# Fetched rows in two runs of 512 bytes, and the bias and the raw tile's steps moved within the turn

### What is the reference?

```python
h = jax.nn.relu(x @ w1 + b1)
msg = ew[:, None] * h[src]
agg = jax.ops.segment_sum(msg, dst, num_segments=x.shape[0])
h = agg @ w2 + b2
return jax.nn.relu(_bn(h, g, b))
```

### What was edited?

A fetched row goes to a tile of its own, `fetched`, with two runs of 512 bytes that lie 64 bytes apart, from two halves of the 1 KB row. ScalarE adds the bias between its two batches, and no longer behind the second. TensorE transposes the raw tile at step 5 (2 before) and multiplies it at step 12 (6 before); VectorE copies it at step 7 (4 before). The tensors that live through the message stages lie on the other side of SBUF.

```diff
@@ -51,6 +51,7 @@
 SHARE = P // 2
 ROW_BATCH = 32
 ROW_BYTES = C * 4
+ROW_GAP = 16
 assert TURN % TURN_BANKS == 0 and TURN % TURN_ONEHOTS == 0 and SHARE == 2 * ROW_BATCH
 assert TURNS % 2 == 1
 assert 0 < STEPS_LEFT <= TURN_BANKS and STEPS_LEFT <= HALVES[0][1] and NODES_PAD * ROW_BYTES < 1 << 24
@@ -777,7 +778,8 @@
 
 
     with phase(nc, name) as (sb, ps, sem, ctx):
-        messages = sb("messages", [P, TURN + 1, C], F32)
+        messages = sb("messages", [P, FETCHED, C], F32)
+        fetched = sb("fetched", [P, 2, CG, P + ROW_GAP], F32)
         row_index = sb("row_index", [1, 2, SHARE], I32)
         indices = sb("indices", [P, TURN], I32)
         onehot = sb("onehot", [P, TURN_ONEHOTS, P], F32)
@@ -839,10 +841,11 @@
                 first = bass.RuntimeValue.of_register_unchecked(regs[n]).with_bounds(
                     min_val=0, max_val=(NODES_PAD - 1) * ROW_BYTES)
                 row = b * SHARE + batch * ROW_BATCH + n
-                eng.dma_start(messages[row:row + 1, FETCHED + place, :].bitcast(U8),
-                              source_bytes[0:1, bass.ds(first, ROW_BYTES)]).then_inc(s_row[b][place], 16)
-
-        def fetch_rows(eng, regs, b, turn, place, reused=True):
+                eng.dma_start(fetched[row:row + 1, place, :, 0:P].bitcast(U8),
+                              source_bytes[0:1, bass.ds(first, ROW_BYTES)].rearrange("a (g n) -> a g n", g=CG)
+                              ).then_inc(s_row[b][place], 16)
+
+        def fetch_rows(eng, regs, b, turn, place, reused=True, half_way=None):
 
             gate(eng, s_column[b], turn * 16 + 16, passed)
             load_offsets(eng, regs, b, 0)
@@ -850,6 +853,8 @@
 
                 gate(eng, s_multiplied, turn * TURN, passed)
             fetch_batch(eng, regs, b, 0, place)
+            if half_way is not None:
+                half_way()
             load_offsets(eng, regs, b, 1)
             fetch_column(eng, b, turn + 1)
             fetch_batch(eng, regs, b, 1, place)
@@ -881,12 +886,9 @@
             fetch_rows(act, regs, 1, 0, 0, False)
             fetch_rows(act, regs, 1, 1, 1, False)
             with act.Fori(0, TURNS // 2 - 1) as i:
-                fetch_rows(act, regs, 1, i * 2 + 2, 0)
-                add_bias(i * 2)
-                fetch_rows(act, regs, 1, i * 2 + 3, 1)
-                add_bias(i * 2 + 1)
-            fetch_rows(act, regs, 1, TURNS - 1, 0)
-            add_bias(TURNS - 3)
+                fetch_rows(act, regs, 1, i * 2 + 2, 0, half_way=lambda: add_bias(i * 2))
+                fetch_rows(act, regs, 1, i * 2 + 3, 1, half_way=lambda: add_bias(i * 2 + 1))
+            fetch_rows(act, regs, 1, TURNS - 1, 0, half_way=lambda: add_bias(TURNS - 3))
             add_bias(TURNS - 2)
             act.wait_ge(s_column[1], 16 * (TURNS + 1))
 
@@ -961,11 +963,10 @@
 
                 for k in range(steps):
                     n = i * TURN + k
-                    slot = FETCHED + place if k == FETCHED else k
                     if with_raw and steps == TURN:
-                        if k == 2:
+                        if k == 5:
                             turn_raw(i)
-                        if k == 6:
+                        if k == 12:
                             multiply_raw(i)
                     if k == Z_PRODUCT and with_chunk:
                         product_of(i - 1, i)
@@ -981,7 +982,8 @@
                         pe.wait_ge(s_message[k], i * 16 + 16)
                     for g in range(CG):
                         last = pe.matmul(partial[:, k % TURN_BANKS, g * P:(g + 1) * P],
-                                         messages[:, slot, g * P:(g + 1) * P], onehot[:, k % TURN_ONEHOTS, :],
+                                         fetched[:, place, g, 0:P] if k == FETCHED else
+                                         messages[:, k, g * P:(g + 1) * P], onehot[:, k % TURN_ONEHOTS, :],
                                          start=True, stop=True)
                     last.then_inc(s_multiplied, 1)
 
@@ -1058,7 +1060,7 @@
                     if with_raw and steps == TURN:
                         if k == 0:
                             take_raw(i, raw_rows(t, place, round_))
-                        if k == 4:
+                        if k == 7:
                             copy_raw(i)
                         if k == 14:
                             scale_raw(i, place, round_ + place)
@@ -2223,7 +2225,7 @@
         t["sums"] = sb("sums", [P, CG, SUM_COLS], F32)
         sums_at = nc.sbuf_base - CG * SUM_COLS * 4
         with ExitStack() as edges:
-            held = lambda n, s, dt: edges.enter_context(nc.sbuf_tensor(n, s, dt))
+            held = lambda n, s, dt: edges.enter_context(nc.sbuf_tensor(n, s, dt, side="right"))
             t["iota_i"] = held("iota_i", [P, P], I32)
             t["iota"] = held("iota", [P, P], F32)
             t["w2"] = held("w2", [P, CG, C], F32)
```

### What did one profiled run look like?

How to read it: one execution, slowest core, us unless ns; L and a number is a source line. 1 busy time by engine, 2 the same in 40 slices (tenths; PEclk the granted TensorE clock), 3 DMA queues, 4 the chain that set the end, 5 groups by cost and what they waited for, 6 DMA issues and landing times. The chain is left out here.

```text
span 7380.8 us, 126204 instructions
## 1 busy us (share of the span) xinstructions
PE 3644.7 (49%) x20431; PEld 3336.7 (45%) x20432; DVE 3189.2 (43%) x9709; ACT 817.5 (11%) x1832; POOL 3741.5 (51%) x3782
## 2 busy tenths in 40 slices
PE   7444444444444444453444444444444343549999
PEld 5344443344433434453333333433333332538998
DVE  5344444444444444463333333333333335655665
ACT  3000000000000000040000000000000002544444
POOL 6444444444444444454444444444444442457777
PEclk9666666666666666676666666666666666559999
DMA  6222222222222222222222222222222221634555
GB/s 226 68 66 66 66 66 67 65 67 67 67 68 67 66 66 66 61 90 68 72 73 69 70 72 72 69 69 69 71 72 72 70 72 54 161 88 73 78 78 77
DMA packets 316892, 561.96 MB, mean 76 GB/s; under 512 B 135390, under 2 KB 202379, under 8 KB 316364
## 3 DMA queue, kind: packets, MB, share of 16 engines
q0 software_dynamic: 190848, 449.23, 23.4%
q1 hardware_dynamic: 98444, 100.65, 4.9%
q10 hardware_dynamic: 27200, 8.60, 0.6%
HBM read 477.60 MB, written 80.47 MB: 76 GB/s over the span
## 5 line engine op out<-in xcount | busy, mean ns | idle before, releaser
L896 POOL DMA_INDIRECT c_messages<-h,c_indices x2931 | 2782.0, 949 | 2887.9 <-DVE c_indices L1016 2053.3
L983 PE MATMUL c_partial<-c_onehot,c_messages 128*128 128x128 f32 x12504 | 2241.1, 345 | 2999.3 <-DMA c_messages<-h 1607.7
L983 PEld LDWEIGHTS c_partial<-c_onehot,c_messages 128*128 128x128 f32 x12504 | 2073.6, 252 | 3174.9 <-DMA c_messages<-h 1620.4
L1080 DVE TENSOR_TENSOR sums<-sums,c_partial 128x256 f32 x3126 | 1315.0, 421 | 3514.2 <-remote 1759.8
L1001 DVE TENSOR_SCALAR c_onehot<-iota,edge_dst,edge_w 128x128 f32<-128x128 f32 x3136 | 1098.8, 351 | 12.8 <-issue 7.8
L878 ACT ACTIVATE sums<-c_z,columns 128x192 f32 (+1 forms) x256 | 93.7, 417 | 5802.4 <-PE c_partial L983 2942.8
L2058 PE MATMUL ffn_ps<-ffn_xT,ffn_w_tile 128*128 128x256 f32 x1680 | 381.5, 380 | 0.0
L2017 POOL DMA_INDIRECT out<-ffn_result,ffn_table x210 | 335.7, 1598 | 90.4 <-issue 55.5
L2058 PEld LDWEIGHTS ffn_ps<-ffn_xT,ffn_w_tile 128*128 128x128 f32 x1680 | 312.2, 191 | 38.3
L1701 POOL DMA_INDIRECT table<-rt_entry,rt_slot x196 | 187.8, 958 | 177.5 <-DVE rt_slot L1849 121.6
L2000 POOL DMA_INDIRECT ffn_rows<-tokens,ffn_table x218 | 237.2, 1088 | 67.9 <-issue 64.3
(11 more groups left out here) (216 smaller groups left out, 3055.7 us busy)
## 6 DMA issues: line engine op xcount, KB each, us to landing
c_messages<-h SPq DMA_DIRECT2D x8320, 1.0 KB
c_messages<-h ACTq DMA_DIRECT2D x8320, 1.0 KB
c_messages<-h,c_indices POOLq DMA_INDIRECT x2931
x<-in_x SPq DMA_DIRECT2D x24, 896.0 KB
h<-pi_h SPq DMA_DIRECT2D x14, 896.0 KB
out<-rt_x SPq DMA_DIRECT2D x14, 896.0 KB
tokens<-rt_tokens SPq DMA_DIRECT2D x14, 896.0 KB
h<-ph_h SPq DMA_DIRECT2D x24, 512.0 KB
```

Of the source, the lines that this page charges most:

```text
L896: pool.indirect_dma_start(messages[:, k, :], None, source, bass.IndirectOffsetOnAxis(ap=indices[:, k:k + 1], axis=0)).then_inc(s_message[k ...
L983: last = pe.matmul(partial[:, k % TURN_BANKS, g * P:(g + 1) * P], messages[:, slot, g * P:(g + 1) * P], onehot[:, k % TURN_ONEHOTS, :], st ...
L1080: dve.tensor_tensor(where, where, partial[:, k % TURN_BANKS, 0:C].rearrange("p (g n) -> p g n", g=CG), ALU.add).then_inc(s_added, 1)
```

### How long did it take before?

| what | before |
| --- | --- |
| time, median of 3 | 7391.33 us |
| profiled execution, its own time | 7382.56 us |
| profiled execution, span | 7380.8 us |
| TensorE busy | 3644.7 us (49%) |
| VectorE busy | 3189.2 us (43%) |
| GpSimd busy | 3741.5 us (51%) |
| DMA queue of the gathers (q0) | 449.23 MB, 23.4% of 16 engines |
| DMA queue q1 | 98444 packets, 100.65 MB, 4.9% |
| DMA queue q10 | 27200 packets, 8.60 MB, 0.6% |
| mean granted clock of TensorE | 0.691 of full speed |

### Faster or slower?

The edit cost 48.3% of the run time.

The kernel after takes 10964.35 us (median of 8, 10940.48 to 10972.4), the kernel before beside it 7389.38 us (median of 8, 7372.18 to 7401.8): a ratio of 1.4833, 95% interval 1.4814 to 1.4852. It is 3575 us slower, and spread over the 130 turns of both layers that is 27.5 us a turn.

A forecast was written before the change was run, and what follows sets the result against it. The prediction took SyncE's issue of 64 rows per turn to bound the message stages; 1 us gained in each of 130 turns gave 7391 - 130 = about 7260 us, range 7060 to 7440 with 8 in 10.

The forecast's parts named there:

- What sets the turn: In the two message stages, SyncE's issue of its 64 row copies was taken to set the turn of about 45 us.
- What a second run costs to issue: Row copies: more pieces should cost little issue time, as a 64-word column fetch takes 0.49 us and row pitch is 0.50.
- The other side of the forecast, 7590 us: SyncE's path: second descriptor adds 0.04 us per issue, 330 us less the 130, ending about 7590 us; chance of slower 0.28.
- The gain from two DMA engines: In GpSimd's bursts, pitch 0.68 us: if queues and gathers meet on one DMA engine, two give part back.
- The bias between the batches and the later steps of the raw tile: ScalarE can afford its wait; TensorE loses waits of 4.6 us per turn, first layer only, mostly hidden behind SyncE's pacing.
- a gain of 130 us from the whole change: SyncE's second batch gains 32 x 0.05 = 1.6 us, counted as 1 us per turn over 130 turns.

### Why was the prediction wrong?

The forecast was 7260 us, and 10964.35 us were measured.

- What sets the turn: I said that SyncE's issue of 64 row copies fills the turn. That held. In the kernel after 64 of SyncE's rows take 68 of the 71 us of a turn, TensorE waits 35.8 us a turn for them, and there is a stretch of 15 us (2035 to 2050 us) in which no engine works at all.
- What a second run costs to issue: this is the step that failed. I said that more pieces should cost little, because a column fetch of 64 words takes 0.49 us and a row has a pitch of 0.50 us with GpSimd mostly quiet. The second reading was wrong: the 30 rows of that pitch start from 1544.91 us on, and GpSimd was not quiet but still started gathers until 1550.64, so that the 0.50 us is an average over a disturbed and a quiet part. Twenty-two rows with GpSimd's gathers away take 6.4 us, 0.30 us each, and the row instruction alone had a median of 225 ns in the trace of before. Beside 225 ns the column's 490 was itself the warning: that copy of 64 separate words holds its queue about twice as long as a copy of one run. In the kernel after the row instruction takes 642 ns.
- The other side of the forecast, 7590 us, had the right mechanism and the wrong size: 0.04 us added to each issue, where 0.42 us were measured (225 to 642 ns). 64 rows x 0.417 us are 26.7 us a turn, and 27.5 us were lost. That the two come so close is partly luck, as the rows that fall in GpSimd's bursts were slow already, with one run: 10 in 15 us in the kernel before.
- The gain from two DMA engines, if the slow issue in GpSimd's bursts came from all meeting on one engine: not seen. Rows in two, four and seventeen runs, on 2, 4 and 1 engines by their completions, take 11078.08, 11103.38 and 11069.41 us. More engines bring nothing there, which speaks against a single engine as the cause; for rows of one run it was not tried.
- The bias between the batches and the later steps of the raw tile: with them alone and the row in one run the kernel took 7346.29 us against 7452.33, ratio 0.9854 (0.9838 to 0.987). I had counted on a gain of 130 us from the whole change, 1 us in each of 130 turns by a quicker second batch on SyncE; the moves give 106 us. That the numbers are near is luck in part, as the gain is not 1 us in every turn: in the traces the stage of the first layer is 67 us shorter with the moves (2957 to 2890 us) and that of the second is 34 us longer (2916 to 2950). Which of the moves brings it is open. The two runs lose more than thirty times as much.

The last gather beside those 30 rows, from the timeline of the kernel before:

```profile
1550.64 0.95 POOL L896 DMA_INDIRECT c_messages<-h,c_indices  x1 [0.30 <-issue]
```

The main cause of the measured outcome: a row copy of two runs holds its issuing queue for 642 ns in place of 225, 64 times a turn on each of two queues, and SyncE's issue sets the turn. With the two runs alone the kernel took 11078.08 us against 7452.33; with the row back in one run and all else kept it took 7346.29. With the two runs on ScalarE's queue alone it took 9431.64 us, and then that queue was full, 53.8 us of rows in a turn of 60.0 us, while SyncE started no row for 12 us of one. A smaller part of the loss comes from the queues slowing each other: ScalarE's row instruction takes 646 ns when both have two runs, 570 ns when it alone has. What inside the issue makes the step from one run to several, and whether a run broken on one side of the copy alone would do it, was not tried. Nor was it tried why GpSimd's bursts slow the issue.

The granted clock of TensorE fell from 0.691 to 0.628 in the mean. It was at 0.50, the 1.2 GHz level, in the 15 us in which no engine worked and TensorE waited for rows. It does not make up the time: TensorE was busy for 3487.9 us in the kernel after and 3644.7 before, and what was added is its wait.

### What carries over to other kernels?

Where many small copies feed a step, read the length of one DMA-issuing instruction and the pitch of a stretch in which nothing disturbs it, and multiply by the number of copies in a round before anything on the DMA engines is considered: here 64 x 0.42 us a turn outweighed all the rest. Keep such a copy a single contiguous run; if it must be broken, two copies of one run each (10247.7 us) were cheaper than one copy of two (11078.08 us). An average over a batch that another engine disturbs in part is no price for an instruction.

### What did the runs show of the hardware?

- A copy of one contiguous run takes its queue 214 to 225 ns (medians), at 512 bytes as at 1 KB. A copy of 2, 4 or 17 runs takes 634 to 647 ns with both queues at it, whether it posts 2, 4 or 1 completions.
- The two issuing queues are not independent: a copy of two runs on ScalarE's queue takes 570 ns beside copies of one run on SyncE's and beside none, and 646 ns beside copies of two. SyncE's copies of one run take 258 ns beside ScalarE's of two, 225 otherwise.
- While GpSimd gathers, copies are issued more slowly: in the kernel before, SyncE started 10 rows in the 15 us from 2021 to 2036 us, in which 11 gathers start, and 22 in the 6.4 us from 2037.3 us on.
- A stalled issue cost all engines: TensorE's mean busy share went from 49% to 32%, with the same instructions.
